# Row maxima turned through memory instead of on TensorE, in an attention and mixture-of-experts kernel

### What is the reference?

```python
xn = _layernorm(x)                                   # x: (1, 4096, 256)
q, k, v = split(einsum('bte,fe->btf', xn, in_proj_weight))   # 16 heads of 16
q = q / sqrt(16)
attention = einsum('bhtd,bhkd->bhtk', q, k) + mask   # causal
x_att = einsum('bhtk,bhkd->bhtd', softmax(attention), v)
out_att = einsum('bte,fe->btf', x_att, out_proj_weight)

scores = softmax(xn @ wg); gates, idx = top_k(scores, 2)     # 8 experts
h = silu(einsum('ecd,ehd->ech', disp, fc1_w) + fc1_b)        # hidden 1024
y = einsum('ech,ehd->ecd', h, fc2_w) + fc2_b
combined = sum(gates[..., None] * ybuf[pos], axis=1)
out_ffn = layernorm(xn + combined) * gamma + beta
return x + out_att + out_ffn
```

### What was edited?

In every round but the first, an R step no longer uses PE. DVE splits the 128x8 tile of maxima in place into high and low parts in SBUF (halves_q), the sync engine's queue writes the 128x16 tile to a scratch in memory (row_d), waits until it has landed, and reads it back with four transfers, each of 512 single f32 values at a stride of 16 values, into the four rows of the operand. Round 0 keeps PE's turn, since its R steps share the old code.

The other part: the three order strings are new; in the first round the product of O and the reciprocals is made by DVE and not by POOL; the loads of earlier rounds' attention output (ao) for the output stage start at the end of round 6 and go on chunk by chunk, each with a semaphore of its own, and six of the eight land in the space of the gathered rows 3, 6 and 7, whose gathers wait for the turns of the output stage; weights wo and gamma are loaded at the second O step of the last round.

```diff
...
 FIRST_ORDER = (
-    "M0M1M2M3M4M5M6M0M1R2M3M4M5M6M0M1M2M3M4M5M6S0M1S2M3S4S5M6S1M0M2R3M4M6S5M1M0M2VM3S5M4S6M5M1VM0M6S2M3M4S5S1M0M6M2"
...
+    "M0M1M2M3M4M5M6M0M1M2M3M4R5M6M0M1M2M3M4M5M6M0M1M2M3M4S5S6S0R1M2M3S5S6M4M0M1M5M2M6S3M4M0M1VS3M5M2S6M3S4M6VM0S1S5"
...
 ORDER = (
-    "S3S1M0M6S2S5M4F3M1S0M2S6M5VM4S1S2M3S0M5M6VM1M2S4F03S5M6FS1M4FS2M5FS6M1FS4M2FS5M6FM1M4FM2M5VGS6S1M4S2M5S0VO6VG"
...
+    "S1S2S6M5M4S3M0F1S5M2M6VM4S3S0M2F61M5S4S3FM0S2M4FM5M3M0S4VFS2S5FM4S3FM0S2FS5M4FM3GM0GVS2M5M4M3VM0S6S5M4S3S1O2M0"
...
+        row_d = dram("row_d", (2, P, 4 * TPC))
...
+        halves_q = sb("halves_q", [P, 2, 2, 2, TPC], F32R)
...
-        bao = [rows_g[:, 6 + i // 2, i % 2] for i in range(4)] + 2 * [
+        bao = [rows_g[:, 3, 0], rows_g[:, 3, 1], rows_g[:, 6, 0], rows_g[:, 6, 1], rows_g[:, 7, 0], rows_g[:, 7, 1]] + [
             w2_sb[0][:, i * BT:(i + 1) * BT, :] for i in range(2)]
...
             def load_ao(c):
                 done = 2 * DH * (ROUNDS - 1)
-                sp.dma_start(bao[c][:, :, 0:done], ao_t[:, c * BT:(c + 1) * BT, 0:done]).then_inc(ao_loaded(c)[0], 16)
+                sp.wait_ge(ao_store[c % 2], 16 * ((ROUNDS - 2) * (NC // 2) + c // 2 + 2))
+                sp.dma_start(bao[c][:, :, 0:done], ao_t[:, c * BT:(c + 1) * BT, 0:done]).then_inc(ao_load[c], 16)
...
+            def load_late(c):
+                if c + 2 < NC:
+                    load_ao(c + 2)
+                if c == 0:
+                    load_xn(0)
+                if c == 1:
+                    load_xn(1)
+                    sp.wait_ge(pv_done, P_SLOTS // GROUP + (ROUNDS - 1) * N_V)
+                    sp.dma_start(wo_sb, wo.rearrange("(c p) f -> p c f", p=P)).then_inc(late_dma, 16)
+                    sp.dma_start(gam, gamma.rearrange("(a d) -> a d", a=1).broadcast_to([P, D])).then_inc(late_dma, 16)
+
+            def turned_rows_out(c, later, par):
+                for s in range(2):
+                    for h in range(2):
+                        a, row = TPC * h, HALF * h + ROWS + s
+                        sp.dma_start(q_op[(par + later) % 2][row:row + 1, c * CH:(c + 1) * CH].bitcast(F32)
+                                     .rearrange("o (t q) -> o t q", t=TPC),
+                                     rows[a:a + TPC, c % 2, s, :].bitcast(F32)).then_inc(row_dma[c % 2], 16)
...
-                if last:
-                    begin_last()
...
                         rows_out.reach(row_count(x, r))
-                        for s in range(2):
-                            for h in range(2):
-                                a, row = TPC * h, HALF * h + ROWS + s
-                                sp.dma_start(q_op[(par + x[2]) % 2][row:row + 1, c * CH:(c + 1) * CH].bitcast(F32)
-                                             .rearrange("o (t q) -> o t q", t=TPC),
-                                             rows[a:a + TPC, c % 2, s, :].bitcast(F32)).then_inc(row_dma[c % 2], 16)
-                    elif x[0] == "O" and not last:
+                        if plan is not FIRST:
+                            n = row_count(x, r) - NC - LEAD
+                            sp.dma_start(row_d[c % 2], halves_q[:, c % 2].rearrange("p h s t -> p (h s t)").bitcast(F32)
+                                         ).then_inc(row_store, 16)
+                            sp.wait_ge(row_store, 16 * n)
+                            by_row = row_d[c % 2].rearrange("(o p) (x t) -> o x t p", o=1, t=TPC)
+                            for s in range(2):
+                                for h in range(2):
+                                    row = HALF * h + ROWS + s
+                                    sp.dma_start(q_op[(par + x[2]) % 2][row:row + 1, c * CH:(c + 1) * CH].bitcast(F32)
+                                                 .rearrange("o (t p) -> o t p", t=TPC), by_row[:, 2 * h + s],
+                                                 allow_slow_non_contiguous=True).then_inc(row_dma[c % 2], 16)
+                        else:
+                            turned_rows_out(c, x[2], par)
+                    elif x[0] == "O" and last:
+                        load_late(x[1])
+                    elif x[0] == "O":
                         c = x[1]
+                        if r == ROUNDS - 2 and c >= NC - 2:
+                            sp.wait_ge(v_ready, ROUNDS)
+                            load_ao(c - NC + 2)
...
-                    if x[0] == "O" and plan is not LAST:
+                    if x[0] == "O" and plan is PLAN:
...
-                    if i == 6:
-                        wait(b_turn, 4)
+
+                    if i in (3, 6, 7):
+                        wait(b_turn, {3: 2, 6: 4, 7: 6}[i])
...
-                    elif kind == "R":
+                    elif kind == "R" and plan is FIRST:
                         _, c, later = x
                         maxima.reach((r + later) * NC + c + 1)
                         turn(take_bank(x, plan, r)[0:8, 0:P], neg[:, c % 2], ident[:, :]).then_inc(row_done, 1)
...
+                        if plan is not FIRST:
+                            maxima.reach((r + later) * NC + c + 1)
+                            row_loads[c % 2].reach(64 * ((r + later) * (NC // 2) + c // 2 + 1))
+                            whole = neg[:, c % 2].rearrange("p (h t) -> p h t", h=2)
+                            v.tensor_copy(halves_q[:, c % 2, :, 0], whole).then_inc(row_high, 1)
+                            highs.reach(row_count(x, r))
+                            v.tensor_tensor(halves_q[:, c % 2, :, 1], whole, halves_q[:, c % 2, :, 0].bitcast(F32),
+                                            ALU.subtract).then_inc(row_free, 1)
+                            continue
...
-                        o_outs.reach(r * NC + c - 1)
+                        o_outs.reach(r * NC + c - (plan is PLAN))
                         v.tensor_reduce(o_sum[:, b].rearrange("p j h w -> p (j h) w"), o, AX.X, ALU.add).then_inc(rden_done, 1)
                         rdens.reach(2 * (r * NC + c) + 1)
                         v.reciprocal(rden[:, b], o_sum[:, b, :, :, DH]).then_inc(rden_done, 1)
 
 
+                        if plan is PLAN:
+                            continue
+                        rdens.reach(2 * (r * NC + c) + 2)
                         if plan is LAST:
-                            rdens.reach(2 * (r * NC + c) + 2)
-                            dve.wait_ge(*ao_loaded(c))
-                            v.tensor_tensor(bao[c][:, :, (ROUNDS - 1) * 2 * DH:].rearrange("p j (h d) -> p j h d", h=2),
-                                            o_sum[:, b, :, :, 0:DH], rden[:, b].unsqueeze(3).broadcast_to([P, TPC, 2, DH]),
-                                            ALU.mult).then_inc(o_out, 1)
+                            dve.wait_ge(ao_load[c], 16)
+                            to = bao[c][:, :, (ROUNDS - 1) * 2 * DH:]
+                        else:
+                            ao_stores[b].reach(16 * (c // 2 + 1))
+                            to = ao_sb[:, b]
+                        v.tensor_tensor(to.rearrange("p j (h d) -> p j h d", h=2), o_sum[:, b, :, :, 0:DH],
+                                        rden[:, b].unsqueeze(3).broadcast_to([P, TPC, 2, DH]), ALU.mult).then_inc(o_out, 1)
...
```

More of the change, by code:

```diff
@@ new lines @@
+    "M2M4M3O6S1M0S5VM2M4S1M3S5M6S0R2M1M5S4M0S3M6M2M4VS1S3M5S0M6M2M1M4M5S3S0M6VM2M3S0S1M4S5VM0M1S6S2S3M5M4M6S0M2S1V"
+    "S3M5S0M4M1M6VM2S3S5M0S4S1M6M3M2S5M4VS0S1R6M5O3S2S0M4S1S6M5VM3S2M0M1S4M6M5VM2M3M4M0S1S6S5M1S2S6S3VM5S4M2M0M6S1"
+    "S3VM5M4S2M1M0S3S6M5M4M2VS3S1M6S0M5M4M3S2S1S6M0VM5M2S1M4S6S3M0VS5M1S2M6M3M4S0VM5S1S2S6S0M3S4M1S5M2R6VM3S0S4M1M5"
+    "S2VM6M0M3S4F2M1M5M4M6O0VM3M1F52FS4FS6FM0M3S4FS1FS6FM0M4S3S1FM6GVF03S4S1GM6FFM5M4FFS6FM1S5FS4M2FM6M1O5GF2M4M6VV"
+    "S1M0S5M4F26GFS1M0FM5FM4FM0FM3M5S1FS4FM0GM3S1VF54FM0S3FM2M1FFM3FM0FM2FFM1M3FGFM6M0S2S1FM3FM6S2FM0S1FM3FM2M6S1VV"
@@ new lines @@
+    "F03S1M4FS5M2FS6S1FM4S5FS2M6FM1S4FS5M6FM2GM4F1R5M6M2VVM4S5M0S6F21FM4GM5FFS6M0FS4M3FS5S6S0FS4FM3GM5M6M0GVVF43M5"
+    "M2FS6FM0M1S5FS2FM6S0M5FM1S2FS6M0FS5M2FFM1S6M0M5VVS2S6M1M0FFS5FS2M1M6S0FM5FS2S1FM0S6VS5M2S1M6S3S4VS0M5S2S1S3M6V"
+    "S4M0M5S2M6S1VM3F04S2M5M1FM6S3FS2M5FFM1S3S6M2FFM5FM3M1VGM6M2GS5M3S1VM0S6M2S4F3M5S1M0M6VM2M4O5R0F63S2M1FS4FS5FM2"
+    "S0S4M1VS5S2M0S4M1FFS5S2FS0FGM4M1M5M2GVVF04M1M6FFM5S2FS3M1FM6S2FM5FS3M1M2S6FFS5M3S1S2M6VFM5M3S1S6FFS2FM5M1S3VV"
+    "S6M2S5M3S1FFS6FM2S5S3S1VF65M3S0FS4FM1S2M0VM3S4M1S2FS0FS4FS3S2M1M0FFM4M3GF1M2M0VS4M3VM6S2S0F31GFM4M2FFS6M0S4FS2"
@@ L82 @@
+    "M5FM6S0FS4M5FM2M0VM6M4GGS5M2M0S3VM6S4S1M2M5S0O6R3M2S4S5S1VS6S0M4M5S3S1VS2S6M0M4S3S5VS1S2M0S6S3M4VVF51M0S2M4S6F"
+    "FM3M2S0FS6FS4M3M2S0FS6FM4M3FS0M2M6VVM4M3FFM0S2FS6S4FM3FM2M0S6FS4FS3M6M2FS0S4VS6M2S3S0M4S1VF56M2S3S4S0VFM1S3FM2"
+    "M4FM0S3FS1M2FS4M3M0FS1FGM2M4R3GR1VS0S2M4M5VS3M1S6M4S0S5O2M1M3S6S4VM0S2S5S6S1M4VM3S2S0M5S6S4VM1M2M3S0S5S6VM4M1"
+    "S0S2F53M6FM4S1M0VS2M6S1M4FS0FM2M6FM1S4M0S2FS6FM1M4FM0M2VVM6S1M4S0FS2FM6S1S4M0FM2FS6M1S4FFM0M2M6M4S1VVFFR0O1R2"
 )
 ORDER = (
```

(39 more changed lines are left out.)

15 lines of the change are left out of this document (2 added, 13 removed).

### Where does the old version spend its time?

The page is one execution under the profiler, slowest core; times in us unless marked ns, Lnnn a source line. Parts: engine busy times, 40 slices in busy tenths (PEclk is TensorE's granted clock), DMA queues, the critical chain, the costliest instruction groups (busy, mean ns, idle before and its releaser), DMA issues. The chain is left out here.

```text
span 2149.9 us, 44431 instructions
## 1 busy us (share of the span) xinstructions
PE 2042.5 (95%) x17512; PEld 1245.6 (58%) x17512; DVE 1631.8 (76%) x3050; ACT 1542.3 (72%) x3258; POOL 740.6 (34%) x718
## 2 busy tenths in 40 slices
...
GB/s 178 270 147 24 51 52 18 13 30 53 41 32 42 58 53 37 36 59 48 47 36 33 53 42 50 34 48 53 37 36 59 53 42 36 100 21 16 123 121 152
DMA packets 108721, 130.92 MB, mean 61 GB/s; under 512 B 41106, under 2 KB 84628, under 8 KB 106980
## 3 DMA queue, kind: packets, MB, share of 16 engines
q1 hardware_dynamic: 99428, 108.90, 22.3%
...
## 5 line engine op out<-in xcount | busy, mean ns | idle before, releaser
L1253 DVE TENSOR_REDUCE part<-bank 128x1 f32<-128x512 f32 (+3 forms) x2304 | 1354.6, 640 | 393.9 <-PE bank L978 298.6
L832 ACT ACTIVATE zone<-bank 128x512 f32<-128x512 f32 (+3 forms) x2304 | 1155.8, 570 | 454.0 <-PE bank L999 283.3
L978 PE MATMUL bank<-k_op,q_op 48*128 48x512 f32 (+3 forms) x2304 | 834.4, 491 | 22.9 <-DMA k_op<-qk_d 15.9
L999 PE MATMUL bank<-q_op,k_op 50*128 50x512 f32 (+3 forms) x2304 | 814.2, 476 | 35.2 <-DMA q_op<-rows 32.6
L1029 PE MATMUL bank<-zone,v_op 128*17 128x512 f32 (+3 forms) x4608 | 572.5, 569 | 3.6 <-ACT zone L832 3.4
L999 PEld LDWEIGHTS bank<-q_op,k_op 50*128 50x128 f32 x2304 | 351.9, 188 | 278.5 <-issue 110.1
L978 PEld LDWEIGHTS bank<-k_op,q_op 48*128 48x128 f32 x2304 | 357.2, 190 | 211.4 <-issue 104.4
L727 POOL TENSOR_TENSOR tanh<-tanh,zone 128x512 f32<-128x512 f32 x160 | 205.2, 1282 | 695.0 <-ACT tanh L853 694.6
L1082 PE MATMUL bank<-slab_xt,w_sb 64*128 64x256 f32 x2560 | 399.7, 382 | 0.1
L1096 PE MATMUL bank<-w_sb,zone 64*128 64x256 f32 x2560 | 386.2, 381 | 3.1 <-DVE part L1253 2.5
L1096 PEld LDWEIGHTS bank<-w_sb,zone 64*128 64x128 f32 x2560 | 286.6, 187 | 35.0 <-issue 9.7
...
## 6 DMA issues: line engine op xcount, KB each, us to landing
...
```

What stands on the lines that cost most here:

```text
L832: s.activation(prob[:, k % P_SLOTS, off:], bank[plan.bank[x]][:, 0:CH - off], ACT.Exp).then_inc(s_done, 1)
L978: last = t.matmul(o[:, 0:w], q_[own, i * P:(i + 1) * P], km[own, j * CH:j * CH + w], start=True, stop=True)
L999: last = t.matmul(o[:, 0:CH - off], k_[own, b * P:(b + 1) * P], q[own, c * CH + off:(c + 1) * CH], start=True, stop=True)
L1253: v.tensor_reduce(part[:, h, i, j:j + 1], bank[plan.bank[x]][:, 0:w], AX.X, ALU.max).then_inc(m_free, 1)
```

### How fast was the old version?

| | |
|---|---|
| time, median of 3 runs | 2153.63 us (2153.18 to 2154.7) |
| the profiled execution | 2151.6 us, span 2149.9 us |
| PE busy | 2042.5 us (95%) |
| DVE busy | 1631.8 us (76%) |
| ACT busy | 1542.3 us (72%) |
| POOL (GpSimd) busy | 740.6 us (34%) |
| mean busy share of the DMA engines, 150 to 200 us | 0.55 |
| the same, 1000 to 1300 us | 0.22 |
| packets on all queues | 108,721 (41,106 of them under 512 B) |
| granted PE clock, 150 to 200 us | 0.53 |
| granted PE clock, 1000 to 1300 us | 1.00 |

### What was predicted before the run?

The prediction took PE to bound the kernel where most of the change acts, and summed 2153.6 - 13.5 + 2 - 4 + 2.4 = 2140.5 us. It predicted 2140 us, with a range of 2125 to 2158.

### Faster or slower?

New time over old: 0.9973, so close to no change.

The changed kernel takes 2147.53 us (median of 13 runs, 2143.7 to 2152.2) against 2154.7 us of the kernel before in the same comparison (2148.48 to 2158.07): a ratio of 0.9973, 95% interval 0.9962 to 0.9984. That is about 7 us or 0.3% faster, where 13.6 us were forecast.

A forecast was written before the change was run, and what follows sets the result against it.

The forecast's parts named there:

- The worth of the turns: Rounds 1 to 7: dropping 52 of PE's 64 turns of the maxima, 0.26 us each, saves 13.5 us.
- Some 25 us lie between a chunk's R and its first S: By the new order, 25 us or more there, so rows landing after 10 to 15 us hold nobody up.
- The last round: Earlier loads and new order at the kernel's end: nothing that the prediction could price.
- Four-byte pieces: Added transfers: 106,496 pieces; a chunk's 2048 take 158 us of one engine, or 10 us spread over 16.
- The 2 us set aside for contention: Added transfers share the engines with other loads, so a little time comes back: 2 us.
- Round 0: First round: 25 M steps before the first S gain perhaps 4 us; O's product on DVE costs 2.4 us.
- The rival: Rounds 1 to 7: four-byte pieces make S steps and slab turns wait 3 to 5 us each, 2165 us; slower: 0.15.

### Why the forecast of 2140 us had the direction and not the size

The main cause: the gain of the change comes from round 0, which has a new order and where the product of O was moved from POOL to DVE, and most of it is given back by a middle order that was needed so that the slow trip through memory comes in time. With the new first order and this product on DVE alone, and PE's turns kept, the kernel took 2134.8 us (ratio 0.9932); the whole change took 2147.5 us (0.9973). In the profiled executions, front and round 0 went from 456.2 to 437.3 us, the six middle rounds from 1392.4 to 1406.1 us, and the rest from 301.3 to 299.0 us. The forecast had its gain in the middle rounds, by the turns, and 1.6 us in round 0. That the direction came out right is luck: the middle rounds, which were to carry it, got slower.

- **The worth of the turns: wrong, and this is the step that carried the sum.** The forecast took the busy time of 52 turns, 0.26 us each, as 13.5 us of saved PE time, because PE was busy for over 99% of a middle round. With the same old middle order a round took 231.3 us with its eight turns and 231.1 us without (there the rows came by quick contiguous transfers, so that none was late): 2 us in six rounds, where their busy time is 12.5 us. Two things show in the traces. Right behind a turn of 0.27 us the next step came only 0.21 or 0.11 us earlier. And of what was won, part was gone again within a few steps: the M step behind one V group started 0.98 us after it without the turn and 1.19 us with it, but the next V group started 1.87 us after the first in both runs. Over a round three turns kept 0.11 us each. So PE, busy by the profile, isn't what sets the pace between every two of its steps; what sets it at these places isn't shown. The Trainium skill, "TensorEngine Tiling (Array Packing)", Key Properties, says that changing the tiling mode drains TensorE. At this place the next weight load, the turn's in one run and the M step's in the other, came after 0.85 us without any, which fits, but no run here changes the mode alone.
- **"Some 25 us lie between a chunk's R and its first S": right for the middle rounds, wrong for the last, and its price was left out.** The new order does give 24 to 60 us in the steady rounds. In the old one two chunks of each round had about 8.4 us, enough for PE's turn and not for the trip: with the trip and the old middle order the kernel took 2213.9 us and its middle rounds about 246 us. The new order pays for the distance: with transfers so quick that neither order waits for rows in the middle rounds, a round took 233.7 us in the new order and 231.1 us in the old one; over all six 1407.3 against 1390.5 us. That is the 16.8 us that the forecast put at nothing. In five steady rounds (1168.2 against 1157.1 us) half of the difference is idle time of PE, 10.7 against 5.2 us: a round has four short waits, 0.7 us for ACT's copy of O, 0.6 us for DVE's sum of O and 0.6 us for DVE's maxima in two, where the old order has the first alone. The other half is PE busy for longer with the same steps. The first middle round adds 5.7 us (239.1 against 233.4), and there the clock stood at 0.50 for 6.8 us in the new order. The forecast read the new order for distances and not for what else it makes PE wait for.
- **The last round was called unpriceable, and hid two terms.** There S wanted the last chunk's rows about 6.5 us after their split and got them after 12.2 us: a wait of 5.6 us, and 6.8 us at the half clock, of which PE was busy for 3.6. With quick transfers the last round and output stage took 292.0 us in place of 299.0, so its new order and loads bring about 7 us against the 299.4 us with the old ones, and the late rows take them back. What the new order takes away there is a wait of PE of 5.6 us for DVE's maxima, which the kernels with the old last order have.
- **Four-byte pieces: right that they disturb nobody, right in what they take.** The forecast had 10 to 15 us from the split to the landing; the last round shows 12.2 us. The share of the queue grew from 22.3% to 26.9%, and with the pieces gone a middle round stayed at 233.7 us. The 2 us set aside for contention weren't needed. The Trainium skill, "DMA: Bandwidth & Descriptors", Rules for kernel authors, says that a transfer whose last dimension isn't contiguous becomes one descriptor for each element; the trace agrees: with contiguous reads the queue moved 105,668 packets in place of 212,580.
- **Round 0: wrong in sign for the product on DVE, and far too small for the pair.** The forecast counted the product of O on DVE as a cost of 2.4 us and the new order as a gain of 4 us. The new first order with the product left on POOL took 2168.1 us, 17 us slower than before; with the product on DVE it took 2134.8 us, 33 us less. So the pair brings 15.5 us where the forecast had 1.6. With the product on POOL, POOL scatters slots until 216 us and makes its first product at 228.4 us, the sync queue waits for it, and the rows of the next chunk stand behind that wait: in one piece PE waited 41.7 us. With DVE the first product is stored at 181.6 us and not at 228.8 us.
- **The rival, late rows in each of seven rounds and 2165 us, didn't come in the changed kernel.** There late rows cost the last round alone, and an order cost the six others. It came where the old middle order was kept: with the trip put into the kernel before and nothing else, PE waited for rows 19 times, 47.6 us in all, and the kernel took 2249.1 us.

What stays open: why PE is busy for longer in the new middle order, since no single swap was tried; what the product of O on DVE brings in the old first order, and what the new last order and loads bring apart, since neither was run alone. The kernel with round 0's part alone and the one with quick transfers in the old middle order lie 15.3 us apart (2134.8 and 2119.5 us), of which the profiled executions show 5 us: 2.0 in the middle rounds, 5.6 in the last round and output stage, less 2.6 in round 0, and the one of the former kernel was 10.5 us below its median.
